# Kernel of attention and a gated network in one: two layer norms applied by POOL, one earlier turn of the maxima, merged stack loads, output waits by half

**Trace summary.** One profiled execution on the slowest core, in us unless ns is written; L12 is line 12 of the kernel. 1 busy time (PEld: TensorE's weight loads), 2 busy tenths in 40 slices (PEclk: granted clock), 3 DMA queues, 4 the chain that ended last, 5 costly groups with the idle time before them and its releaser, 6 DMA issues.

```text
span 1861.9 us, 25697 instructions
## 1 busy us (share of the span) xinstructions
PE 1578.7 (85%) x8384; PEld 660.8 (35%) x8384; DVE 1238.7 (67%) x3476; ACT 1090.8 (59%) x2167; POOL 585.9 (31%) x878
## 2 busy tenths in 40 slices
PE   3479798898889988898888988898898998698866
PEld 1123233443334333443334333443334432243232
DVE  2388587668866787577876687667875678476123
ACT  2136476655856477565756467665766566465733
POOL 3534253401633035411543026420534026110300
PEclk9679899999999999999999999999999999899978
DMA  2716725342373235441373234650463223500300
GB/s 83 124 39 93 127 69 91 77 80 33 109 110 72 46 82 107 91 89 24 113 108 75 51 66 105 102 97 13 115 101 78 41 59 104 81 24 1 104 12 23
DMA packets 103030, 140.57 MB, mean 75 GB/s; under 512 B 14192, under 2 KB 66544, under 8 KB 102896
## 3 DMA queue, kind: packets, MB, share of 16 engines
q1 hardware_dynamic: 102896, 138.92, 37.8%
HBM read 87.23 MB, written 50.86 MB: 74 GB/s over the span
## 4 chain that ended last, share of the span: by engine, by line
PE 58%; DMA 11%; ACT 10%; DVE 9%; POOL 6%; issue 4%; SPq 2%; ACTq 0%; POOLq 0%; DVEq 0%
PE ps L848 56%; DMA heads_dram<-osb 4%; ACT prob L621 4%; DMA recip_dram<-den 4%; DVE ps L741 3%; DVE mx L745 2%; DMA xn<-in_x 2%; ACT prob L674 1%; POOL raw L486 1%; DMA QS<-shp 1%; POOL rot L494 1%; ACT osb L613 1%; PE ps L902 1%; POOL prob L514 1%; POOL res L526 1%
## 5 line engine op out<-in xcount | busy, mean ns | idle before, releaser
L621 ACT ACTIVATE prob<-ps 128x512 f32<-128x512 f32 (+1 forms) x1280 | 645.0, 560 | 201.1 <-PE ps L848 197.7
L741 DVE CUSTOM_DVE_ANT_0 ps<-ps,mask 128x128 f32<-128x128 f32 (+3 forms) x1024 | 481.8, 515 | 294.5 <-PE ps L848 293.0
L848 PE MATMUL ps<-KS,QS 96*128 96x512 bf16 (+3 forms) x1536 | 465.8, 340 | 65.4 <-DVE mx L741 20.8
L848 PE MATMUL ps<-QS,KS 99*128 99x512 bf16 (+3 forms) x1536 | 443.9, 340 | 82.8 <-ACT prob L621 43.0
L514 POOL TENSOR_SCALAR_AFFINE_SELECT prob<-prob 128x256 f32<-128x256 f32 (+1 forms) x384 | 190.6, 499 | 983.5 <-ACT prob L621 983.0
L745 DVE TENSOR_REDUCE mx<-ps 128x1 f32<-128x512 f32 x512 | 326.4, 684 | 90.9 <-PE ps L848 89.4
L848 PE MATMUL ps<-prob,V 128*32 128x512 f32 (+3 forms) x3072 | 327.5, 514 | 48.1 <-ACT osb L613 35.6
L848 PEld LDWEIGHTS ps<-KS,QS 96*128 96x128 bf16 x1536 | 141.3, 99 | 420.9 <-DVE mx L741 164.3
L848 PEld LDWEIGHTS ps<-QS,KS 99*128 99x128 bf16 x1536 | 142.8, 100 | 289.7 <-ACT prob L621 166.7
L848 PE MATMUL ps<-oT,w_s 128*128 128x512 f32 x384 | 188.5, 614 | 0.0
L848 PE MATMUL ps<-prob,w_s 64*128 64x256 f32 (+2 forms) x576 | 159.4, 478 | 25.1 <-ACT prob L674 24.2
(11 more groups left out here) (86 smaller groups left out, 1455.5 us busy)
## 6 DMA issues: line engine op xcount, KB each, us to landing
KS<-k_parts_dram SPq DMA_DIRECT2D x192, 128.0 KB, 7.2
QS<-q_parts_dram SPq DMA_DIRECT2D x192, 128.0 KB, 7.7
q_parts_dram<-parts SPq DMA_DIRECT2D x32, 384.0 KB, 3.3
k_parts_dram<-parts SPq DMA_DIRECT2D x32, 384.0 KB, 2.9
heads_dram<-osb SPq DMA_DIRECT2D x24, 512.0 KB, 3.8
xn<-in_x SPq DMA_DIRECT2D x8, 1024.0 KB, 8.3
res<-in_x SPq DMA_DIRECT2D x8, 1024.0 KB, 6.9
out_y<-res SPq DMA_DIRECT2D x8, 1024.0 KB, 8.3
```

Of the source, the lines that this page charges most:

```text
L621: a.activation(prob[:, buffer(b, step, pair), h % 2, 0:w], ps[:, s_bank(n), 0:w], ACT.Exp, scale=float(D) ** -0.5).then_inc(s_free, 1)
L741: v.tensor_tensor_reduce(out=bank, in0=bank, in1=mask[:, off:off + w], scale=1.0, scalar=NEG, op0=ALU.add, op1=ALU.max, accum_out=mx[:, g ...
L848: return t_.matmul(dst, lhsT, rhs, start=first, stop=last)
```

**Old kernel.**

| what | value |
|---|---|
| time, median of 3 runs | 1863.67 us (1859.52 to 1866.82) |
| the profiled execution | 1863.64 us, span 1861.9 us |
| TensorE matmuls busy | 1578.7 us, 85% |
| VectorE busy | 1238.7 us, 67% |
| ScalarE busy | 1090.8 us, 59% |
| POOL busy | 585.9 us, 31% |
| chain that ended last | PE 58%, DMA 11%, ACT 10%, DVE 9%, POOL 6% of the span |

**Task.**

```python
x = L0_attn_x                                   # (8, 1024, 256), f32
x = x + attention(layernorm(x))                 # 16 heads of 16, rope on q and k, causal softmax, @ Wo + bo
n = layernorm(x)
x = x + ffn(n)
...
# ffn: a gate from the mean over the sequence, and three cycles of
h = gelu(out @ w1 + b1)                         # 256 -> 256 -> 128 -> 64 -> 1
h = gelu(h @ w2 + b2)
h = gelu(h @ w3 + b3)
tf = sigmoid(h @ w4 + b4)
out = out + (0.1 + adaptive_range * (0.7 * gf + 0.3 * tf - 0.5) * 2) * twist(out)
# layernorm: (x - mean) / sqrt(var + 1e-5)
```

**Change tried.** The turn of the maxima of head group 1 is at step 4 instead of 7 (outside the first frame), and that of group 3 at step 21 instead of 20; the units and the uses of bank 7 are dealt out anew. The rows of the two DRAM buffers of parts lie in the order in which the stacks need them (the columns of Wqkv and the rope tables are permuted to match), so that three pairs of transfers, in place of six, load each stack. A copy of an output chunk waits only for stores that overlap its own half. Both layer norms are applied by POOL (subtract, multiply) instead of by ScalarE (scale, bias), and the two small POOL operations that made the bias are gone. Adding `bo` to the residual begins at step 35, two blocks a step; the store of the output and the load of the residual are two steps later.

```diff
-Q_PARTS = [0, 0, 1, 1, 0, 2]
-K_PARTS = [0, 1, 0, 1, 2, 0]
+Q_PARTS = [0, 0, 0, 1, 1, 2]
+K_PARTS = [0, 1, 2, 0, 1, 0]
...
-BANK7 = {0: ("rope", NEXT, 0), 1: ("v", NEXT, 0), 3: ("rope", NEXT, 1), 5: ("wo", PAST, 0), 6: ("rope", NEXT, 2),
-         7: ("turn", NOW, 1), 8: ("wo", PAST, 1), 9: ("rope", NEXT, 3), 10: ("v", NEXT, 1), 11: ("wo", PAST, 2),
-         12: ("wo", PAST, 3), 13: ("v", NEXT, 2), 14: ("ln2", PAST, 0), 15: ("ln2", PAST, 1), 16: ("v", NEXT, 3),
-         18: ("ln2", PAST, 2), 19: ("ln2", PAST, 3),
-         20: ("turn", NOW, 3), 21: ("y", PAST, 0), 22: ("y", PAST, 1), 23: ("rope", NEXT, 4), 24: ("y", PAST, 2),
-         25: ("y", PAST, 3), 26: ("rope", NEXT, 5), 29: ("rope", NEXT, 6), 32: ("rope", NEXT, 7),
+BANK7 = {0: ("rope", NEXT, 0), 1: ("v", NEXT, 0), 3: ("rope", NEXT, 1), 4: ("turn", NOW, 1), 5: ("wo", PAST, 0),
+         6: ("rope", NEXT, 2), 8: ("wo", PAST, 1), 9: ("rope", NEXT, 3), 10: ("v", NEXT, 1), 11: ("wo", PAST, 2),
+         12: ("wo", PAST, 3), 13: ("v", NEXT, 2), 14: ("ln2", PAST, 0), 15: ("ln2", PAST, 1), 18: ("ln2", PAST, 2),
+         19: ("ln2", PAST, 3),
+         20: ("v", NEXT, 3), 21: ("turn", NOW, 3), 22: ("y", PAST, 0), 23: ("rope", NEXT, 4), 24: ("y", PAST, 1),
+         25: ("y", PAST, 2), 26: ("rope", NEXT, 5), 27: ("y", PAST, 3), 29: ("rope", NEXT, 6), 32: ("rope", NEXT, 7),
          34: ("turn", NEXT, 0), 35: ("xn", LATER, 0), 36: ("xn", LATER, 1), 37: ("xn", LATER, 2),
          38: ("xn", LATER, 3)}
-BANK7_0 = {t: use for t, use in BANK7.items() if t not in (20, 34, 35, 36)}
-BANK7_0 |= {27: ("turn", NOW, 3), 34: ("xn", LATER, 0), 35: ("xn", LATER, 1), 36: ("turn", NEXT, 0)}
+BANK7_0 = {t: use for t, use in BANK7.items() if t not in (4, 21, 34, 35, 36)}
+BANK7_0 |= {7: ("turn", NOW, 1), 27: ("turn", NOW, 3), 34: ("xn", LATER, 0), 35: ("xn", LATER, 1),
+            36: ("turn", NEXT, 0)}
...
-UNITS_F = {(1, 0): 3, (4, 0): 0, (1, 1): 1, (2, 0): 1, (3, 0): 2}
+UNITS_F = {(1, 0): 3, (4, 0): 0, (1, 1): 0, (2, 0): 3, (3, 0): 1}
...
-UNITS_L = [2, 3, 4, 6, 1, 4, 5, 1, 1, 6, 1, 6, 8, 0, 2, 2, 7, 6, 5, 2]
-UNITS_T = [7, 2, 3, 8, 0, 4, 0, 0, 9, 0, 1, 7, 1, 2, 4, 4, 8, 5, 5, 4]
+UNITS_L = [7, 1, 5, 4, 0, 5, 4, 2, 0, 8, 1, 4, 6, 2, 6, 2, 6, 5, 5, 1]
+UNITS_T = [8, 4, 4, 6, 0, 7, 0, 0, 7, 0, 1, 6, 1, 2, 3, 5, 6, 4, 4, 4]
...
+BANDS = [(0, 3), (3, 5), (5, 6)]
 STACKS = [(17, NEXT, 0), (20, NEXT, 1), (0, NOW, 2), (3, NOW, 3)]
 STATS, AGGR, RSTD, APPLY = 20, 24, 25, 27
-OUT_STORE, RES_LOAD, BO = 27, 30, 32
+OUT_STORE, RES_LOAD, BO = 29, 32, 35
...
-        q_dram = nc.dram_tensor("q_parts_dram", (C, 3, T), BF16, kind="Internal").ap()
-        k_dram = nc.dram_tensor("k_parts_dram", (C, 3, T), BF16, kind="Internal").ap()
+        q_dram = nc.dram_tensor("q_parts_dram", (3, NG, D, HG, T), BF16, kind="Internal").ap()
+        k_dram = nc.dram_tensor("k_parts_dram", (3, NG, D, HG, T), BF16, kind="Internal").ap()
...
-                sp.dma_start(dram[tile * P:(tile + 1) * P, :, c * CW:(c + 1) * CW],
-                             parts[:, u % 2]).then_inc(p_st[u % 2], 16)
+                dst = dram[:, 2 * tile:2 * tile + 2, :, :, c * CW:(c + 1) * CW]
+                sp.dma_start(dst.rearrange("p g d j t -> (g d j) p t"), parts[:, u % 2]).then_inc(p_st[u % 2], 16)
...
             def load_stack(b, g, bands):
                 if live(b - 1):
                     sp.wait_ge(s_mm, exp_at(b - 1, NS * g + NS - 1, HG - 1))
                 for n in range(2):
                     sp.wait_ge(p_st[n], 16 * (4 * b + 2 * (g // 2 + 1)))
-                for r in bands:
-                    for st, dram, part in ((KS, k_dram, K_PARTS[r]), (QS, q_dram, Q_PARTS[r])):
-                        src = dram[g * HG * D:(g + 1) * HG * D, part, :]
-                        sp.dma_start(st[D * r:D * (r + 1), g, :, :],
-                                     src.rearrange("(j d) t -> d j t", d=D)).then_inc(stk[g], 16)
+                first, last = bands
+                rows = slice(D * first, D * last)
+                sp.dma_start(KS[rows, g, :, :],
+                             k_dram[K_PARTS[first]:K_PARTS[last - 1] + 1, g]).then_inc(stk[g], 16)
+                sp.dma_start(QS[rows, g, :, :], q_dram[Q_PARTS[first], g].unsqueeze(0)
+                             .to_broadcast([last - first, D, HG, T])).then_inc(stk[g], 16)
...
-                        load_stack(b + whose, g, (2 * (t - first), 2 * (t - first) + 1))
+                        load_stack(b + whose, g, BANDS[t - first])
...
-            def std(count, n, blocks, mv_ready, rs_ready):
-                pool.wait_ge(mv_ready, count + 1)
+            def root(n, blocks, rs_ready, done):
                 r = rstd[:, n, blocks]
                 g.tensor_scalar(r, mv[:, n, blocks, 1], EPS, None, ALU.add).then_inc(rs_ready, 1)
-                pool.wait_ge(rs_ready, 4 * count + 1)
+                pool.wait_ge(rs_ready, done + 1)
                 g.tensor_tensor(r, r, power[:, blocks], ALU.pow).then_inc(rs_ready, 1)
-                pool.wait_ge(rs_ready, 4 * count + 2)
-                g.tensor_tensor(shift_n[:, n, blocks], mv[:, n, blocks, 0], r, ALU.mult).then_inc(rs_ready, 1)
-                pool.wait_ge(rs_ready, 4 * count + 3)
-                g.tensor_scalar(shift_n[:, n, blocks], shift_n[:, n, blocks], -1.0, None, ALU.mult)\
-                    .then_inc(rs_ready, 1)
+            def std1(b):
+                pool.wait_ge(n1_mv, b + 1)
+                root(0, slice(0, TB), n1_rs, 2 * b)
+            def apply1(b, t):
+                pool.wait_ge(n1_rs, 2 * (b + 1))
+                g.tensor_scalar(xn[:, t], xn[:, t], mv[:, 0, t, 0:1], rstd[:, 0, t:t + 1],
+                                ALU.subtract, ALU.mult).then_inc(n1, 1)
+            def std2(b, c):
+                n = 2 * b + c
+                pool.wait_ge(n2_mv, n + 1)
+                root(1, slice(4 * c, 4 * c + 4), n2_rs, 2 * n)
+            def apply2(b, t):
+                pool.wait_ge(n2_rs, 2 * (2 * b + t // 4 + 1))
+                g.tensor_scalar(xn[:, t], res[:, t], mv[:, 1, t, 0:1], rstd[:, 1, t:t + 1],
+                                ALU.subtract, ALU.mult).then_inc(n2, 1)
...
-                if live(b) and BO <= t < BO + TB:
-                    n = t - BO
+                if live(b) and BO <= t < BO + TB // 2:
                     pool.wait_ge(r_ld, 16 * (b + 1))
-                    g.tensor_tensor(res[:, n], res[:, n], bo_s[:], ALU.add).then_inc(r_bo, 1)
+                    for n in (2 * (t - BO), 2 * (t - BO) + 1):
+                        g.tensor_tensor(res[:, n], res[:, n], bo_s[:], ALU.add).then_inc(r_bo, 1)
                 if live(b + PAST) and t in LN2_RSTD:
-                    c = LN2_RSTD[t]
-                    std(2 * (b + PAST) + c, 1, slice(4 * c, 4 * c + 4), n2_mv, n2_rs)
+                    std2(b + PAST, LN2_RSTD[t])
+                if live(b + PAST) and t in LN2_APPLY:
+                    for q in range(2):
+                        apply2(b + PAST, LN2_APPLY[t] + q)
                 if live(b + LATER) and t == RSTD:
-                    std(b + LATER, 0, slice(0, TB), n1_mv, n1_rs)
+                    std1(b + LATER)
+                if live(b + LATER) and APPLY <= t < APPLY + TB:
+                    apply1(b + LATER, t - APPLY)
...
-            def apply(count, n, src, t, rs_ready, out_ready):
-                act.wait_ge(rs_ready, 4 * count)
-                a.activation(xn[:, t], src[:, t], ACT.Identity, bias=shift_n[:, n, t:t + 1],
-                             scale=rstd[:, n, t:t + 1]).then_inc(out_ready, 1)
-            def norms(b, t):
-                if live(b + PAST) and t in LN2_APPLY:
-                    n, f = LN2_APPLY[t], b + PAST
-                    for q in (n, n + 1):
-                        apply(2 * f + n // 4 + 1, 1, res, q, n2_rs, n2)
-                if live(b + LATER) and APPLY <= t < APPLY + TB:
-                    apply(b + LATER + 1, 0, xn, t - APPLY, n1_rs, n1)
             def copy_out(b, step):
                 g, c = step // NS, STEPS[step % NS][0]
                 act.wait_ge(pv, pv_at(b, step, 1))
-                if c == 0:
-                    for m, (of, _) in enumerate(STORES.values()):
-                        if of == (g - 1) % NG and (g > 0 or live(b - 1)):
-                            act.wait_ge(o_st[m], 16 * (b + (g > 0)))
+                for m, (of, q) in enumerate(STORES.values()):
+                    if of == (g - 1) % NG and (g > 0 or live(b - 1)) and q.start <= c * CW < q.stop:
+                        act.wait_ge(o_st[m], 16 * (b + (g > 0)))
                 a.activation(osb[:, c * CW:(c + 1) * CW], ps[:, 6, :], ACT.Copy).then_inc(o_free, 1)
...
-                norms(b, t)
...
-                    v.stream_shuffle(swp[:], raw[:, (8 * b + u) % 3], [d ^ 1 for d in range(32)]).then_inc(v_ord, 1)
+                    v.stream_shuffle(swp[:], raw[:, (8 * b + u) % 3], [d ^ HG for d in range(32)]).then_inc(v_ord, 1)
...
-                    pe.wait_ge(stk[g], 16 * 2 * len(Q_PARTS) * (n // AB + 1))
```

(16 more changed lines are left out.)

**Predicted.** The prediction took TensorE, busy for 85% of the span, to bound the kernel. Its sum was 1863.7 - 50 (two stalls) - 8 (norms off ScalarE) + 15 (crowded steps) = about 1820 us, 8 times in 10 between 1788 and 1850.

**After the run.** Run time went up by 11.5%.

The changed kernel takes 2075.45 us (median of 4 runs, 2069.42 to 2091.6), the kernel before 1862.98 us beside it: a ratio of 1.1153, with a 95% interval of 1.1087 to 1.122. The profiled execution has a span of 2073.7 us.

What follows compares the result with a forecast made beforehand.

Steps and rivals of the forecast that it cites:

- the merged loads halve the issues in SyncE's queue and help a little: Stack loads on SyncE: merging them halves the issues in the queue that also carries the shifts; a little help, no size.
- The two stalls: TensorE just after the frame turns: waits for the output bank (35.6 us) and group 1's shifts (32.6 us); 50 us gained.
- the forecast's 22 us for this wait: Output bank: the copy waits only for its own half's store, which takes about two thirds off TensorE's 35.6 us.
- the 727 ns of an addition of the same shape: POOL: each of 128 added norm applications takes no more than its two-input addition, at most 93 us in all.
- the forecast's strongest way to a slower kernel: POOL's norms delay its rope subtractions; ScalarE's 73.5 us wait doubles and reaches TensorE; near 1880 us; chance of slower 0.07.
- The forecast's 8 us for the relief of ScalarE: ScalarE: norms of 73.6 us leave it, but it is not the limit, so only 8 us gained.
- The forecast's 15 us for crowded steps: Steps that become crowded: about 15 us of the gain is given back to other waits.

**Why the prediction was wrong.**

The forecast was 1820 us, in a range of 1788 to 1850; the kernel took 2075.45 us, and the direction was wrong too.

**The main cause: merged stack loads that run on two or three of the 16 DMA engines.** The step that failed was one sentence, that the merged loads halve the issues in SyncE's queue and help a little; it gave them no term in the sum and did not ask how many DMA engines a merged load runs on. They do halve the issues. But, by the count of small packets, a load whose source has an outer dimension of 3 parts (or whose broadcast has 3 copies) runs on 3 engines, and one with 2 on 2, where each load of 16 rows ran on 16. The packets under 512 B fell by 4,800, the number that this deal gives, and in 54% of the time in which any packet was under way, two or three were; with the loads split, 16 to 18 were in 58% of it. The stacks and all that is queued behind them then land late: a store of heads took 23.98 us in the chain (10.83 before), 8 KB of shifts 24.17 us (2.81 before), while the 16 engines were busy for 24% on the mean. With the loads split into 16 rows again and all else as changed, the kernel took 1882.79 us, 192.7 us less; with the merged loads alone put into the kernel before it took 2084.79 us in one run (1858.42 without them). With K's parts laid out so that a merged load of 48 rows has one dimension of 48 (and Q split), it took 1867.01 us in one run: the shape is at fault, not the merging (Q's merged loads in such a shape were not tried).

**The two stalls: the mechanism was right, the gain went into a new wait.** The forecast took 50 us for a copy that no longer waits for the other half's store and for shifts that are issued before the reciprocals' store. With the loads split into 16 rows and all else as changed, TensorE's wait for the output bank fell from 35.6 to 20.0 us and that for the shifts from 32.6 to 7.3 us: 40.9 us. The 20.0 us that are left at the output bank come in 38 waits of at most 0.7 us, and ScalarE's copy waits for no store any more; the forecast's 22 us for this wait was too large, 15.6 went. But TensorE's wait for the stacks rose from 18.4 to 65.4 us, 47.0 more. The sooner turn deals the first seven units of head group 2 at step 5, where the old tables begin it at step 8, and its stack is still loaded from step 0. With the loads split and the old tables of turns and units put back, this wait was 17.8 us; that for the shifts was 70.8 us, and the time 1915.15 us. So the new tables (the sooner turn, and the units and uses of bank 7 dealt out with it) are worth some 30 us once the other edits are in, but they move the wait more than they remove it. The forecast looked at what the two stalls waited for and not at what the moved units would wait for next.

**The norms: a size was off, the time hardly moved.** The forecast bounded a norm on POOL by the 727 ns of an addition of the same shape. It took 1298 and 1221 ns, 160.4 us in all and not at most 93. ScalarE's wait for POOL's rope subtraction rose from 73.5 to 130.1 us, as the forecast's strongest way to a slower kernel had it, but it isn't what made the kernel slow: with both norms back on ScalarE and the loads merged the kernel took 2069.99 us in one run, and with the loads split 1878.66 us against 1882.79 with the norms on POOL. The forecast's 8 us for the relief of ScalarE don't show either.

**What the forecast gave back too little for, and what stays open.** With the loads split the kernel is 26 us slower than before, and the waits for the stacks, the shifts and the output bank add only 6 us to their sum. Most of the rest is TensorE's wait for row maxima from VectorE: 59.5 us where it was 40.3, and 39.8 with the loads split and the old tables put back. So these 19.2 us came with the new tables; which of the turn, the uses of bank 7 and the deal of the units brings them was not isolated. The forecast's 15 us for crowded steps stand against 47.0 us more for the stacks and 19.2 for the maxima. All waits of TensorE's matmuls rose by 25.0 us in that kernel, from 269.2 to 294.2, about its loss. It stays open why the shifts cost 70.8 us with the old tables and 32.6 before. The new order of rows in DRAM, with which the packets under 8 KB fell from 102,896 to 78,321 as the loads read longer rows, and the later `bo` additions are candidates; neither was tried alone.

**What to carry to other kernels.**

Before merging small transfers, look at the outermost dimension of both sides: a merged transfer or a broadcast with 2 or 3 in front can lose most of the DMA engines, and everything queued behind it pays. The sign in a profile is transfers that take longer while the DMA share falls, and a count of small packets that falls by more than 16 for each transfer saved (here 4,800 for 192; with K merged on all engines it fell by 1,024 for 64 fewer). When work is moved forward to dodge one wait, ask which load it now comes too early for.

**What the runs showed that was not expected.**

A few engines keep a good part of the traffic. In the stall of the changed kernel (1076 to 1104 us) a DMA share of 24% moved 78 GB/s; with the loads split, in the burst just after the same point (976 to 990 us), a share of 100% moved 120 GB/s. By those rows a busy engine moved about 20 GB/s in the first case (78 / (0.24 x 16)) and 7.5 in the second. The single packets agree: one of 8 KB took 0.41 us on the mean of the changed kernel and 0.99 us with the loads split. Spreading 16-row loads over all engines brings far less than the number of engines suggests. The rows of the kernel with the loads split:

```profile
962.00:976.00 14.00, 7.62 (x51) 3.01 (x48) 8.01 (x25) 7.07 (x15) 5.74 (x8) 0.90 0.68 97
976.00:990.00 14.00, 13.47 (x66) 4.89 (x66) 7.38 (x24) 8.09 (x16) 1.32 (x3) 0.86 1.00 120
```

A subtraction and a multiplication in one POOL instruction, with a number for each row, took longer than POOL's addition of two tensors of the same shape. In the changed kernel (count | busy us, mean ns | idle before):

```profile
L479 POOL TENSOR_SCALAR xn<-xn,mv,rstd 128x256 f32<-128x256 f32 x64 | 82.9, 1298 | 0.2
...
L489 POOL TENSOR_SCALAR xn<-res,mv,rstd 128x256 f32<-128x256 f32 x64 | 77.5, 1221 | 0.3
...
L541 POOL TENSOR_TENSOR res<-res,bo_s 128x256 f32<-128x256 f32 x64 | 45.2, 730 | 6.2 <-DMA res<-in_x 6.2
```

TensorE's granted clock also fell in the idle time: 0.71 on the mean in the stall of the changed kernel, where TensorE was busy for 12.04 of 28 us, after 1.00 in the 56 us before it, so part of the stall was at 1.2 GHz, the lower of its two levels. Over the whole span its busy time rose by only 22.3 us (1601.0 against 1578.7), so the clock is a small part of the loss.
